# The last pass of a two-FFN, one-attention block: value products, gates and sums tile by tile

## The chip, the cores and the metric

The kernel runs on the 8 cores of one Trainium2 chip. Each core works on 4 of the 32 sequences and exchanges nothing with the others. The metric is the device time of the slowest core in microseconds (us), the median over several runs. Engines are named as in the profile: PE is TensorE (PEld its weight loads), DVE is VectorE, ACT is ScalarE, POOL is GpSimd, SP is SyncE, which issues the stores; DVEq and SPq are the queues of instructions in front of an engine.

## The reference

Input x is 32 x 512 x 256 in fp32. Three steps each add to x:

```python
x = x + 0.5 * ffn(layernorm(x), W_r, W_k, W_v, mu_r, mu_k)
x = x + attn(layernorm(x), Wq, Wk, Wv, Wo, bo)
x = x + 0.5 * ffn(layernorm(x), W_r, W_k, W_v, mu_r, mu_k)

def ffn(x, ...):
    x_prev = x shifted by one position, zeros first
    xr = mu_r * x + (1 - mu_r) * x_prev
    xk = mu_k * x + (1 - mu_k) * x_prev
    r = sigmoid(xr @ W_r.T)
    k_act = relu(xk @ W_k.T) ** 2
    return r * (k_act @ W_v.T)
```

The attention has 16 heads of 16 channels, with a softmax over the scores that are summed over all positions.

## The kernel before

A core has B = 4 sequences of S = 512 positions, which lie in SBUF as T = 4 tiles of 128 positions on partitions and C = 256 channels; `res[b]` holds x and takes each step's sum. There are eight FFN passes, `FFNS`, numbered q = 0 to 7: 0 to 3 are the first FFN of the four sequences, 4 to 7 the second. Pass 7 is the last of all, for sequence 3, and pass 6 the one in front of it, for sequence 2. Buffers of a pass alternate by q % 2.

Each product is made to nearly full fp32 precision out of three products: both operands are split into a high part (`_h`, rounded) and a low part (`_l`, the rest). For a product "high" means the high part of the data with both parts of the weight, "low" the low part of the data with the high part of the weight. In a pass: `k_high`, `k_low` give k; ScalarE makes relu and twice the square (`square_high` for the high part, `square` in fp32); `act_low` (line 243) on VectorE subtracts the two for the low part. `r_high` and `r_low` give r, for which `mix_low` (line 236) has made the low part of the mixed input. `make_gate` (line 591) takes tanh of r/2 into `gate`. `v_high` and `v_low` (lines 330 and 338) give v in PSUM. `apply_gate` (line 728) makes (gate + 1) x v on VectorE, and `add_ffn` (line 274) adds that to `res`, on VectorE or GpSimd as `ADD_BY` says. SP stores the parts of `res` in order (line 298) as soon as their sum is made.

PSUM has four areas, `ps_a` to `ps_d`, of two banks each; two tiles of 256 channels fill a bank. `PSUM` says which product uses which area and what has to be done first. In pass 7 r lies in `ps_a` and v in `ps_c`; v of pass 6 lies in `ps_b`; `ps_d` serves the attention alone, which is over by then.

A pass is cut into `PARTS`: two halves of two tiles for passes 0 to 6; for pass 7 the first half and then the two tiles of the second half, for gate, sum and store. The order of every engine is written out by hand, as one list of calls for each. They end, before the change, with:

```python
# tensor
r_high(7, 0); r_high(7, 1); r_low(7); v_high(7, 0); v_low(7, 0); v_high(7, 1)
v_low(7, 1)
# scalar
make_gate(6); square(7); make_gate(7)
# vector
act_low(dve, 6); apply_gate(6, 0); mix_low(dve, 7, "r")
act_low(dve, 7); apply_gate(6, 1); add_ffn(dve, 6, 0); apply_gate(7, 0); add_ffn(dve, 7, 0)
apply_gate(7, 1); apply_gate(7, 2); add_ffn(dve, 7, 1); add_ffn(dve, 7, 2)
# gpsimd
mix_low(pool, 6, "r"); add_ffn(pool, 6, 1)
```

Engines wait for each other by semaphores (`Signal`, `wait_ge`); the waits stand ahead of the instruction that needs them, in the order of the code.

Of the kernel before, what the change touches and what calls it, by code (L numbers as in the profile page):

```python
# [20 lines left out]
ACT = mybir.ActivationFunctionType  # L21
# [3 lines left out]
P = 128  # L25
# [9 lines left out]
NORM_A_BY = ["dve", "dve", "act", "dve", "dve", "dve", "act", "act"]  # L35
MIX_LOW_BY = {"k": ["dve", "pool", "dve", "pool", "pool", "pool", "dve", "dve"], "r": ["pool", "pool", "pool", "pool", "pool", "pool", "pool", "dve"]}
ACT_LOW_BY = ["dve", "dve", "dve", "dve", "dve", "dve", "dve", "dve"]
ADD_BY = ["dve", "dve", "pool", "pool", "pool", "dve", "dve", "pool", "dve", "dve", "dve", "dve", "dve", "pool", "dve", "dve", "dve"]
BIAS_BY = ["pool", "pool", "pool", "pool"]
HEADS_HIGH_BY = ["act", "dve", "act", "dve"]  # L40

# [12 lines left out]
def shared_at(signals, by, i, k=None):  # L54

    return signals[by[i]].at(by[:i].count(by[i]), k)


def macaron(nc, x, f_wk, f_wr, f_wv, wk, wo, wq, wv, mu_in, bo_in, masks, out):
    B, S, C = x.shape  # L60
    T = S // P
    N = C // P
# [7 lines left out]
    HALVES = [slice(h * T // 2, (h + 1) * T // 2) for h in range(2)]  # L70
    TILES = [range(T)[half] for half in HALVES]

    PARTS = [HALVES] * (2 * B - 1) + [[HALVES[0], slice(T - 2, T - 1), slice(T - 1, T)]]

    x_t = x.rearrange("b (t p) c -> b p t c", p=P)
    out_t = out.rearrange("b (t p) c -> b p t c", p=P)
# [1 line left out]
    with ExitStack() as ctx:  # L78
# [4 lines left out]
        def signal(name, per=1):  # L83
            return Signal(ctx.enter_context(nc.semaphore(name)), per)
# [61 lines left out]
        def tok(ps):  # L146
            return ps[:, :].rearrange("p (t c) -> p t c", t=T)
# [154 lines left out]
        def _(pe):  # L302
# [22 lines left out]
            def tokens_high(ps, w_h, w_l, src_h, tiles=range(T), chunks=range(N)):  # L325

                for t in tiles:
                    for c in chunks:
                        for k, wp in enumerate((w_h, w_l)):
                            pe.matmul(tok(ps)[:, t, :], src_h[:, c, t * P:(t + 1) * P], wp[:, c, :],  # L330
                                      start=(t % 2 == 0 and c == 0 and k == 0), stop=False, skip_group_check=True)

            def tokens_low(ps, w_h, src_l, halves, halves_done):

                for half in halves:
                    for t in range(T)[half]:
                        for c in range(N):
                            done = pe.matmul(tok(ps)[:, t, :], src_l[:, c, t * P:(t + 1) * P], w_h[:, c, :],  # L338
                                             start=False, stop=(c == N - 1), skip_group_check=True)
                    done.then_inc(halves_done.sem, 1)  # L340
# [37 lines left out]
            def v_high(q, h):  # L378

                ps, freed = PSUM["v", q]  # L380
                if freed:
                    pe.wait_ge(*freed)
                pe.wait_ge(*act_h_made.at(q))
                pe.wait_ge(*w_low_made["fv"].at(0))
                tokens_high(ps, WH["fv"], WL["fv"], act_h[q % 2], TILES[h])

            def v_low(q, h):
                pe.wait_ge(*shared_at(act_l_made, ACT_LOW_BY, q))
                tokens_low(PSUM["v", q][0], WH["fv"], act_l[q % 2], [HALVES[h]], v_done)

            def gram(b):

# [118 lines left out]
            v_high(5, 1); v_low(5, 1); turn_f(7, 0); turn_f(7, 1); k_high(6, 0); k_high(6, 1); k_low(6)  # L511
            k_high(7, 0); k_high(7, 1); k_low(7); r_high(6, 0); r_high(6, 1); r_low(6); v_high(6, 0); v_high(6, 1)
            v_low(6, 0); v_low(6, 1); r_high(7, 0); r_high(7, 1); r_low(7); v_high(7, 0); v_low(7, 0); v_high(7, 1)
            v_low(7, 1)

        @block.scalar
        def _(act):
# [40 lines left out]
            def mix_high(q, j, c):  # L558

                s = q % 2  # L560
                act.wait_ge(*mixed[j].at(q, c + 1))
                if q >= 2:
                    act.wait_ge(*(k_done if j == "k" else r_done).at(q - 2))
                act.activation(mix_h[s][j][:, c, :], mix[s][j][:, c, :], ACT.Copy).then_inc(mixed_h[j].sem, 1)  # L564
# [9 lines left out]
            def square_high(q):  # L574

                if q >= 2:
                    act.wait_ge(*v_done.at(q - 2))
                act.wait_ge(*relu_made.at(q))
                act.activation(act_h[q % 2][:, :, :], act_k[q % 2][:, :, :], ACT.Square).then_inc(act_h_made.sem, 1)  # L579

            def square(q):
                act.activation(act_k[q % 2][:, :, :], act_k[q % 2][:, :, :], ACT.Square).then_inc(act_made.sem, 1)  # L582

            def make_gate(q):

                act.wait_ge(*r_done.at(q))
                if q >= 2:
                    for h in range(2):
                        act.wait_ge(*shared_at(added, ADD_BY, 2 * (q - 2) + h))
                ps = PSUM["r", q][0]  # L590
                act.activation(gate[q % 2][:, :, :], tok(ps), ACT.Tanh, scale=0.5).then_inc(gate_made.sem, 1)  # L591

            def gram_high(b):

# [66 lines left out]
            scale(6, "r", 1); make_gate(5); normalize_f(7, 1); mix_high(6, "k", 1); mix_high(6, "r", 0)  # L661
            mix_high(6, "r", 1); scale(7, "k", 0); scale(7, "k", 1); mix_high(7, "k", 0); mix_high(7, "k", 1)
            relu(6); scale(7, "r", 0); scale(7, "r", 1); square_high(6); relu(7); square(6); mix_high(7, "r", 0)
            mix_high(7, "r", 1); square_high(7); make_gate(6); square(7); make_gate(7)

        @block.vector
        def _(dve):
# [53 lines left out]

            def apply_gate(q, h):
                tiles = PARTS[q][h]
                dve.wait_ge(*gate_made.at(q))
                dve.wait_ge(*v_done.at(q, min(h, 1) + 1))
                ps = PSUM["v", q][0]
                part = gate[q % 2][:, tiles, :]
                dve.scalar_tensor_tensor(out=part, in0=part, scalar=1.0, in1=tok(ps)[:, tiles, :],  # L728
                                         op0=ALU.add, op1=ALU.mult).then_inc(gated.sem, 1)

            def gram_low(b):
# [71 lines left out]
            def add_attention(b, h):  # L803
# [3 lines left out]
                ps = PSUM["o", b][0]  # L807
                dve.tensor_tensor(res[b][:, half, :], tok(ps)[:, half, :], res[b][:, half, :], ALU.add).then_inc(x2_made.sem, 1)

            dve.memset(minus_half[:, :], -0.5).then_inc(halves_set.sem, 1)  # L810
            stats("1", 0, 0); stats("1", 0, 1); moments("1", 0); one_less_mu(); normalize_f(0, 0); stats("1", 1, 0)
            stats("1", 1, 1); mix_prev(0, "k", 0); mix_prev(0, "k", 1); moments("1", 1); mix_low(dve, 0, "k")
# [25 lines left out]
            apply_gate(5, 0); mix_low(dve, 6, "k"); apply_gate(5, 1); mix_prev(7, "k", 0); mix_prev(7, "k", 1)  # L838
            mix_low(dve, 7, "k"); add_ffn(dve, 4, 0); add_ffn(dve, 4, 1); add_ffn(dve, 5, 0); add_ffn(dve, 5, 1)
            mix_prev(7, "r", 0); mix_prev(7, "r", 1); act_low(dve, 6); apply_gate(6, 0); mix_low(dve, 7, "r")  # L840
            act_low(dve, 7); apply_gate(6, 1); add_ffn(dve, 6, 0); apply_gate(7, 0); add_ffn(dve, 7, 0)
            apply_gate(7, 1); apply_gate(7, 2); add_ffn(dve, 7, 1); add_ffn(dve, 7, 2)

        @block.gpsimd
        def _(pool):
            def set_heads():

                pool.wait_ge(constants_in.sem, 16)
                pool.tensor_copy(head_of_all[:, :, :], head_of.unsqueeze(1).to_broadcast([P, GROUP, H])).then_inc(heads_set.sem, 1)

            def root(n, b):

                by = NORM_A_BY[2 * b:2 * b + 2] if n == "a" else NORM_BY[2 * pass_of(n, b):2 * pass_of(n, b) + 2]
                if "act" in by:
                    pool.wait_ge(*moment[n].at(b))
                    pool.tensor_scalar(neg_mean[n, b][:, :], mean_var[n, b][:, :, 0], -1.0, None, ALU.mult).then_inc(neg_mean_made[n, b].sem, 1)  # L856
                pool.wait_ge(*var_made[n].at(b))
                pool.tensor_tensor(rstd[n, b][:, :], var[n, b][:, :], minus_half[:, :], ALU.pow).then_inc(rstd_made[n].sem, 1)  # L858
                if "act" in by:
                    pool.wait_ge(*rstd_made[n].at(b))  # L860
                    pool.wait_ge(*neg_mean_made[n, b].at(0))
                    pool.tensor_tensor(shift[n, b][:, :], neg_mean[n, b][:, :], rstd[n, b][:, :], ALU.mult).then_inc(shift_made[n, b].sem, 1)  # L862

            pool.memset(blank[:, :], 0.0).then_inc(blank_set.sem, 1)  # L864
            pool.wait_ge(halves_set.sem, 1)
            root("1", 0); split_low(pool, "fk"); root("1", 1); split_low(pool, "fv"); set_heads(); mix_low(pool, 0, "r")
            root("1", 2); mix_low(pool, 1, "k"); mix_low(pool, 1, "r"); root("a", 0); split_low(pool, "k")
            root("1", 3); add_ffn(pool, 1, 0); add_ffn(pool, 1, 1); mix_low(pool, 2, "r"); root("a", 1)
            add_bias(pool, 0); add_bias(pool, 1); add_ffn(pool, 2, 0); mix_low(pool, 3, "k"); mix_low(pool, 3, "r")
            root("2", 0); root("a", 2); mix_low(pool, 4, "k"); add_bias(pool, 2); add_ffn(pool, 3, 1); root("a", 3)  # L870
            mix_low(pool, 4, "r"); add_bias(pool, 3); root("2", 1); root("2", 2); mix_low(pool, 5, "k")
            mix_low(pool, 5, "r"); root("2", 3); mix_low(pool, 6, "r"); add_ffn(pool, 6, 1)

# [39 lines left out]
```

## Time and profile before

| | |
|---|---|
| time, median of 3 runs | 152.10 us (151.89 to 152.32) |
| the profiled execution: its own time | 151.54 us |
| the profiled execution: span of the slowest core (7) | 150.0 us |
| spans of the 8 cores | 146.9 to 150.0 us |
| granted TensorE clock, by core | 0.995 to 1.000 of full speed |
| busy: PE, DVE, ACT, POOL | 141.0, 120.7, 101.1, 65.8 us |

The span runs from the first to the last instruction of a core, and all times inside it are counted from its start. The own time of the profiled execution is 1.5 us more than its span. A row of a timeline gives the start, the length of one instruction or of several of a kind in a row, the engine, the line of the kernel, the operation, what it writes and reads, the count (x2), and in brackets how long the engine sat idle before and who ended that. Neighbours on an engine can overlap by about 0.1 us, as the length of one contains the way of its results into memory.

### The profile page before, as it was taken

How to read it: one execution, taken by the hardware profiler on the slowest of the kernel's cores; microseconds unless marked ns; L12 is line 12 of the kernel's file. 1: busy time of each engine (PE TensorE's matmuls, PEld its weight loads, DVE VectorE, ACT ScalarE, POOL GpSimd, SP SyncE). 2: the span in 40 equal slices, each digit the busy share in tenths (PEclk: the TensorE clock that was granted, in tenths of full speed). 3: DMA queues.
4: the chain of work that ended last, by engine and by line, in shares of the span. 5: the costliest groups of instructions: out<-in, count | busy, mean ns of one | idle time of the engine just before them, and what ended most of it. 6: DMA issues, size and time to landing. Idle time of an engine off the chain costs nothing.

```text
span 150.0 us, 3621 instructions; the slowest of 8 cores (146.9 to 150.0 us)
## 1 busy us (share of the span) xinstructions
PE 141.0 (94%) x1038; PEld 132.2 (88%) x1038; DVE 120.7 (80%) x276; ACT 101.1 (67%) x173; POOL 65.8 (44%) x61
## 2 busy tenths in 40 slices
PE   6967899999999999989999999999999999999990
PEld 6957589899979999979999998999988999889990
DVE  0169999998985979996988989789887799988674
ACT  2127999999895996205993167694587977799520
POOL 1052768574575660983309637900063603700040
PEclk9999999999999999999999999999999999999999
DMA  2999500000000000000000000000000000007015
GB/s 66 220 339 308 184 11 2 0 4 0 0 2 0 4 2 0 2 4 0 0 4 0 0 2 4 0 0 0 4 2 0 0 7 0 0 26 258 0 70 210
DMA packets 5825, 6.52 MB, mean 43 GB/s; under 512 B 560, under 2 KB 4912, under 8 KB 5808
## 3 DMA queue, kind: packets, MB, share of 16 engines
q1 hardware_dynamic: 5248, 5.90, 12.5%
q10 hardware_dynamic: 560, 0.40, 1.2%
q8 instruction: 9, 0.15, 0.4%
q14 instruction: 8, 0.07, 0.2%
HBM read 4.20 MB, written 2.10 MB: 42 GB/s over the span
## 4 chain that ended last, share of the span: by engine, by line
PE 82%; ACT 4%; DMA 4%; DVE 4%; issue 3%; POOL 1%; DVEq 0%; ACTq 0%; POOLq 0%
PE ps_c L330 12%; PE ps_a L330 11%; PE ps_d L344 8%; PE ps_d L400 7%; PE ps_c L338 6%; PE ps_a L338 6%; PE ps_c L315 5%; PE ps_b L307 4%; DMA res<-in_x 4%; PE ps_b L330 4%; PE ps_a L466 3%; PE ps_b L338 3%; PE ps_c L321 2%; PE ps_a L307 2%; PE ps_b L315 2%
## 5 line engine op out<-in xcount | busy, mean ns | idle before, releaser
L274 POOL TENSOR_TENSOR res<-res,gate 128x512 f32<-128x512 f32 x5 | 7.1, 1421 | 21.1 <-DVE gate L728 21.1
L682 DVE BATCH_NORM_STATS2 stats<-res 128x6 f32<-128x256 f32 x32 | 11.4, 411 | 5.9 <-DMA res<-in_x 5.8
L856 POOL TENSOR_SCALAR neg_mean<-mean_var 128x4 f32<-128x4 f32 x8 | 1.9, 232 | 29.4 <-DVE mean_var L688 29.4
L528 ACT ACTIVATE z_f<-res,shift,rstd 128x256 f32<-128x256 f32 x22 | 11.8, 596 | 2.6 <-POOL shift L862 2.6
L236 POOL TENSOR_TENSOR mix0r_l<-mix0r,mix0r_h 128x1024 fp32r<-128x1024 f32 x4 | 10.0, 2506 | 3.9 <-ACT mix0r_h L564 3.9
L489 PE MATMUL ps_d<-blank 128*128 128x128 f32 x74 | 10.1, 304 | 1.4 <-POOL blank L864 1.4
L400 PE MATMUL ps_d<-z_a 128*128 128x256 f32 (+1 forms) x64 | 11.3, 329 | 0.1
L400 PEld LDWEIGHTS ps_d<-z_a 128*128 128x128 f32 x64 | 10.0, 190 | 1.4 <-issue 0.5
L489 PEld LDWEIGHTS ps_d<-blank 128*128 128x128 f32 x74 | 9.9, 219 | 1.4 <-issue 1.4
L266 POOL TENSOR_TENSOR res<-res,bo_all 128x1024 f32<-128x1024 f32 x4 | 9.5, 2384 | 2.8 <-ACT z_a L528 2.8
L243 DVE TENSOR_TENSOR act_l<-act_k,act_h 128x1024 fp32r<-128x1024 f32 x8 | 9.7, 1214 | 1.3 <-ACT act_k L582 1.3
L236 POOL TENSOR_TENSOR mix1r_l<-mix1r,mix1r_h 128x1024 fp32r<-128x1024 f32 x3 | 8.0, 2655 | 4.8 <-ACT mix1r_h L564 4.8
L274 DVE TENSOR_TENSOR res<-res,gate 128x512 f32<-128x512 f32 (+1 forms) x12 | 9.5, 823 | 0.2
L624 ACT ACTIVATE prob<-ps_d,low 128x16 f32<-128x16 f32 x4 | 1.1, 275 | 11.2 <-DVE low L764 11.2
L579 ACT ACTIVATE act_h<-act_k 128x1024 fp32r<-128x1024 f32 x8 | 8.5, 1062 | 0.1
L582 ACT ACTIVATE act_k<-act_k 128x1024 f32<-128x1024 f32 x8 | 8.5, 1065 | 0.0
L858 POOL TENSOR_TENSOR rstd<-var,minus_half 128x4 f32<-128x4 f32 x8 | 8.3, 1037 | 0.2
L330 PE MATMUL ps_c<-w_fv_h,act_h 128*128 128x256 f32 x32 | 8.2, 289 | 0.0
L330 PE MATMUL ps_c<-w_fv_l,act_h 128*128 128x256 f32 x32 | 8.0, 282 | 0.0
L591 ACT ACTIVATE gate<-ps_a 128x1024 f32<-128x1024 f32 x5 | 5.1, 1023 | 3.5 <-PE ps_a L338 3.5
L236 POOL TENSOR_TENSOR mix1k_l<-mix1k,mix1k_h 128x1024 fp32r<-128x1024 f32 x3 | 7.2, 2396 | 0.0
L307 PE MATMUL ps_b<-constants,z_f 128*128 128x128 f32 x48 | 6.9, 275 | 0.0
(219 smaller groups left out, 508.5 us busy)
## 6 DMA issues: line engine op xcount, KB each, us to landing
res<-in_x SPq DMA_DIRECT2D x7, 256.0 KB, 7.7
out<-res SPq DMA_DIRECT2D x7, 256.0 KB, 2.7
res<-in_x ACTq DMA_DIRECT2D x1, 256.0 KB, 6.2
w_fk<-in_f_wk SPq DMA_DIRECT2D x1, 256.0 KB, 6.6
w_fr<-in_f_wr SPq DMA_DIRECT2D x1, 256.0 KB, 8.5
w_fv<-in_f_wv SPq DMA_DIRECT2D x1, 256.0 KB, 8.0
w_k<-in_wk SPq DMA_DIRECT2D x1, 256.0 KB, 8.1
wq_d<-in_wq SPq DMA_DIRECT2D x1, 256.0 KB, 8.9
```

The costliest lines, as they stand in the source:

```text
L236: eng.tensor_tensor(mix_l[s][j][:, :, :], mix[s][j][:, :, :], mix_h[s][j][:, :, :].bitcast(F32), ALU.subtract).then_inc(mixed_l[j][MIX_LOW ...
L243: eng.tensor_tensor(act_l[s][:, :, :], act_k[s][:, :, :], act_h[s][:, :, :].bitcast(F32), ALU.subtract).then_inc(act_l_made[ACT_LOW_BY[q]] ...
L274: eng.tensor_tensor(stream, stream, gate[q % 2][:, part, :], ALU.add).then_inc(added[ADD_BY[2 * q + h]].sem, 1)
L307: done = pe.transpose(ps[:, c * S + t * P:c * S + (t + 1) * P], z[:, t, c * P:(c + 1) * P], ident)
L315: pe.matmul(chan(ps)[:, d, :], wp[:, c, d * P:(d + 1) * P], src_h[:, c, :], start=(c == 0 and k == 0), stop=False, skip_group_check=True)
L330: pe.matmul(tok(ps)[:, t, :], src_h[:, c, t * P:(t + 1) * P], wp[:, c, :], start=(t % 2 == 0 and c == 0 and k == 0), stop=False, skip_grou ...
L338: done = pe.matmul(tok(ps)[:, t, :], src_l[:, c, t * P:(t + 1) * P], w_h[:, c, :], start=False, stop=(c == N - 1), skip_group_check=True)
L344: done = pe.matmul(out, lhs, rhs, start=(start and i == 0), stop=(stop and i == len(terms) - 1), skip_group_check=True)
L400: done = pe.matmul(out, za[:, columns.start:columns.start + P], za[:, columns], start=(t == 0 and columns.start == 0), stop=(t == T - 1), ...
L489: pe.matmul(ps_d[:, 0:P], blank[:, :], blank[:, :], start=True, stop=True)
L528: act.activation(z[:, t, :], res[b][:, t, :], ACT.Identity, scale=rstd[n, b][:, t:t + 1], bias=shift[n, b][:, t:t + 1]).then_inc(made.sem, 1)
L682: dve.bn_stats(stats_of[n, b][:, t, :], res[b][:, t, :]).then_inc(stat[n].sem, 1)
```

## The change

The change touches the end of the program alone.

- Pass 7 is cut into four parts of one tile each, for value products, gate, sum and store. `v_high(7, t)` and `v_low(7, t)` now make one tile; the second tile of each half goes to `ps_d` and no longer to `ps_c`, so that no two tiles that follow each other share a bank.
- The tanh of pass 7 is made in two halves, and the first waits for the first half of r alone.
- ScalarE copies the residual of sequence 3 half by half into `ps_b`, once the gates of pass 6 have read v there (`keep_last`); the last four sums (`add_last`) read it from PSUM, not from SBUF, and wait for that copy as well as for their gate.
- `add_ffn(6, 0)` goes from VectorE to GpSimd, so that both sums of pass 6 are made there.
- SP issues four stores of 128 KB for pass 7, where there were one of 256 KB and two of 128 KB.

```diff
-ADD_BY = ["dve", "dve", "pool", "pool", "pool", "dve", "dve", "pool", "dve", "dve", "dve", "dve", "dve", "pool", "dve", "dve", "dve"]
+ADD_BY = ["dve", "dve", "pool", "pool", "pool", "dve", "dve", "pool", "dve", "dve", "dve", "dve", "pool", "pool", "dve", "dve", "dve", "dve"]
...
-    PARTS = [HALVES] * (2 * B - 1) + [[HALVES[0], slice(T - 2, T - 1), slice(T - 1, T)]]
+    PARTS = [HALVES] * (2 * B - 1) + [[slice(t, t + 1) for t in range(T)]]
...
+        LAST = 2 * B - 1
+
+        def value(q, tiles):
+
+            alone = q == LAST and tiles.start % 2 == 1
+            return tok(ps_d if alone else PSUM["v", q][0])[:, tiles, :]
...
-                tokens_high(ps, WH["fv"], WL["fv"], act_h[q % 2], TILES[h])
+                if q < LAST:
+                    tokens_high(ps, WH["fv"], WL["fv"], act_h[q % 2], TILES[h])
+                    return
+                tile = act_h[q % 2][:, :, h * P:(h + 1) * P]
+                product(value(q, PARTS[q][h])[:, 0, :], [(tile[:, c, :], w[:, c, :]) for c in range(N) for w in (WH["fv"], WL["fv"])],
+                        stop=False)
...
+                tile = act_l[q % 2][:, :, h * P:(h + 1) * P]
+                product(value(q, PARTS[q][h])[:, 0, :], [(tile[:, c, :], WH["fv"][:, c, :]) for c in range(N)],
+                        start=False).then_inc(v_done.sem, 1)
...
-            v_low(7, 1)
+            v_low(7, 1); v_high(7, 2); v_low(7, 2); v_high(7, 3); v_low(7, 3)
...
-            def make_gate(q):
-
-                act.wait_ge(*r_done.at(q))
+            def make_gate(q, h=None):
+
+                half = slice(0, T) if h is None else HALVES[h]
+                act.wait_ge(*r_done.at(q, None if h is None else h + 1))
...
-                act.activation(gate[q % 2][:, :, :], tok(ps), ACT.Tanh, scale=0.5).then_inc(gate_made.sem, 1)
+                act.activation(gate[q % 2][:, half, :], tok(ps)[:, half, :], ACT.Tanh, scale=0.5).then_inc(gate_made.sem, 1)
+
+            def keep_last(h):
+
+                act.wait_ge(*gated.at(LAST - 1, h + 1))
+                ps = PSUM["v", LAST - 1][0]
+                act.activation(tok(ps)[:, HALVES[h], :], res[B - 1][:, HALVES[h], :], ACT.Copy).then_inc(kept_made.sem, 1)
...
-            mix_high(7, "r", 1); square_high(7); make_gate(6); square(7); make_gate(7)
+            mix_high(7, "r", 1); square_high(7); make_gate(6); square(7); keep_last(0)
+            make_gate(7, 0); make_gate(7, 1); keep_last(1)
...
-                dve.wait_ge(*gate_made.at(q))
-                dve.wait_ge(*v_done.at(q, min(h, 1) + 1))
-                ps = PSUM["v", q][0]
+                dve.wait_ge(*gate_made.at(q, h // 2 + 1 if q == LAST else 1))
+                dve.wait_ge(*v_done.at(q, h + 1))
                 part = gate[q % 2][:, tiles, :]
-                dve.scalar_tensor_tensor(out=part, in0=part, scalar=1.0, in1=tok(ps)[:, tiles, :],
+                dve.scalar_tensor_tensor(out=part, in0=part, scalar=1.0, in1=value(q, tiles),
...
+            def add_last(h):
+
+                tiles = PARTS[LAST][h]
+                dve.wait_ge(*gated.at(LAST, h + 1))
+                dve.wait_ge(*kept_made.at(h // 2))
+                ps = PSUM["v", LAST - 1][0]
+                dve.tensor_tensor(res[B - 1][:, tiles, :], gate[LAST % 2][:, tiles, :], tok(ps)[:, tiles, :],
+                                  ALU.add).then_inc(added["dve"].sem, 1)
...
-            act_low(dve, 7); apply_gate(6, 1); add_ffn(dve, 6, 0); apply_gate(7, 0); add_ffn(dve, 7, 0)
-            apply_gate(7, 1); apply_gate(7, 2); add_ffn(dve, 7, 1); add_ffn(dve, 7, 2)
+            act_low(dve, 7); apply_gate(6, 1); apply_gate(7, 0); add_last(0); apply_gate(7, 1)
+            add_last(1); apply_gate(7, 2); add_last(2); apply_gate(7, 3); add_last(3)
...
-            mix_low(pool, 5, "r"); root("2", 3); mix_low(pool, 6, "r"); add_ffn(pool, 6, 1)
+            mix_low(pool, 5, "r"); root("2", 3); mix_low(pool, 6, "r"); add_ffn(pool, 6, 0); add_ffn(pool, 6, 1)
```

## Rows read from the trace of the kernel before

**Rows 1.** The page, part 4: the chain that ended last, by engine.

```profile
PE 82%; ACT 4%; DMA 4%; DVE 4%; issue 3%; POOL 1%; DVEq 0%; ACTq 0%; POOLq 0%
```

**Rows 2.** The chain in order of time, near its end: start, length, what.

```profile
145.72 0.49 PE ps_c L338 x4
```

**Rows 3.** Timeline of PE: low products of r, first and last of v.

```profile
142.19 1.12 PE L338 MATMUL ps_a<-w_fr_h,mix1r_l 128*128 128x256 f32 x8
143.15 0.28 PE L330 MATMUL ps_c<-w_fv_h,act_h 128*128 128x256 f32 x1
...
145.55 0.64 PE L338 MATMUL ps_c<-w_fv_h,act_l 128*128 128x256 f32 x4
```

**Rows 4.** Timeline of DVE from 140 us to its last instruction.

```profile
140.02 0.69 DVE L728 SCALAR_TENSOR_TENSOR gate<-gate,ps_b 128x512 f32<-128x512 f32 x1 [1.75 <-ACT gate L591]
140.63 1.22 DVE L236 TENSOR_TENSOR mix1r_l<-mix1r,mix1r_h 128x1024 fp32r<-128x1024 f32 x1
141.76 1.22 DVE L243 TENSOR_TENSOR act_l<-act_k,act_h 128x1024 fp32r<-128x1024 f32 x1
142.90 0.68 DVE L728 SCALAR_TENSOR_TENSOR gate<-gate,ps_b 128x512 f32<-128x512 f32 x1
143.50 0.68 DVE L274 TENSOR_TENSOR res<-res,gate 128x512 f32<-128x512 f32 x1
144.86 0.69 DVE L728 SCALAR_TENSOR_TENSOR gate<-gate,ps_c 128x512 f32<-128x512 f32 x1 [0.68 <-PE ps_c L338]
145.65 0.69 DVE L274 TENSOR_TENSOR res<-res,gate 128x512 f32<-128x512 f32 x1
146.30 0.75 DVE L728 SCALAR_TENSOR_TENSOR gate<-gate,ps_c 128x256 f32<-128x256 f32 x2
146.97 0.75 DVE L274 TENSOR_TENSOR res<-res,gate 128x256 f32<-128x256 f32 x2
```

**Rows 5.** Timeline of SP: the last two stores being issued.

```profile
147.46 0.34 SPq L298 DMA_DIRECT2D out<-res  x1
...
147.90 0.38 SPq L298 DMA_DIRECT2D out<-res  x1
```

**Rows 6.** Timeline of ACT and POOL at the end: last tanh, last sum.

```profile
143.52 1.02 ACT L591 ACTIVATE gate<-ps_a 128x1024 f32<-128x1024 f32 x1 [2.73 <-PE ps_a L338]
143.72 1.61 POOL L274 TENSOR_TENSOR res<-res,gate 128x512 f32<-128x512 f32 x1 [12.62 <-DVE gate L728]
```

**Rows 7.** ACT by line and form: count, busy us, mean ns of one, idle before.

```profile
L619 ACT ACTIVATE gram_k<-ps_d 128x512 f32<-128x512 f32 x4 | 2.4, 600 | 5.8 <-PE ps_d L344 5.7
```

**Rows 8.** DVE by line and form, from 120 us: gates of 256 columns.

```profile
L728 DVE SCALAR_TENSOR_TENSOR gate<-gate,ps_c 128x256 f32<-128x256 f32 x2 | 0.8, 418 | 0.0
```

**Rows 9.** Timeline of POOL and DVE between 60 and 67 us.

```profile
60.30 1.30 POOL L274 TENSOR_TENSOR res<-res,gate 128x512 f32<-128x512 f32 x1 [4.69 <-DVE gate L728]
61.56 2.39 POOL L236 TENSOR_TENSOR mix1k_l<-mix1k,mix1k_h 128x1024 fp32r<-128x1024 f32 x1
63.91 2.83 POOL L236 TENSOR_TENSOR mix1r_l<-mix1r,mix1r_h 128x1024 fp32r<-128x1024 f32 x1
...
61.65 2.85 DVE L274 TENSOR_TENSOR res<-res,gate 128x512 f32<-128x512 f32 x1
...
65.08 0.67 DVE L808 TENSOR_TENSOR res<-ps_c,res 128x512 f32<-128x512 f32 x1
```

**Rows 10.** Timeline of DVE: an instruction with two waits, the late one first.

```profile
115.02 0.69 DVE L796 CAST heads_t_h<-heads_t 128x1024 fp32r<-128x1024 f32 x1 [0.17 <-DVE heads_t L791]
```

**Rows 11.** Timeline of DVE, POOL and PE, 10 to 13 us; one DVE pair at 126.

```profile
10.44 1.71 DVE L694 TENSOR_SCALAR z_f<-res,mean_var,rstd 128x256 f32<-128x256 f32 x2 [1.19 <-POOL rstd L858]
...
10.69 1.31 POOL L258 TENSOR_TENSOR w_fk_l<-w_fk,w_fk_h 128x512 fp32r<-128x512 f32 x1
...
12.30 1.07 PE L307 MATMUL ps_a<-constants,z_f 128*128 128x128 f32 x7 [0.97 <-DVE z_f L694]
...
126.39 0.73 DVE L694 TENSOR_SCALAR z_f<-res,mean_var,rstd 128x256 f32<-128x256 f32 x2
```

More of the change, by code:

```diff
@@ L180, in macaron @@
         act_l_made = {e: signal(f"act_l_made_{e}") for e in ("dve", "pool")}
+        kept_made = signal("kept_made")
         gate_made, gated = signal("gate_made"), signal("gated", 2)
@@ L384, in v_high @@
                 pe.wait_ge(*w_low_made["fv"].at(0))
-                tokens_high(ps, WH["fv"], WL["fv"], act_h[q % 2], TILES[h])
+                if q < LAST:
[4 more added lines that the diff above has]
+                        stop=False)
             def v_low(q, h):
                 pe.wait_ge(*shared_at(act_l_made, ACT_LOW_BY, q))
-                tokens_low(PSUM["v", q][0], WH["fv"], act_l[q % 2], [HALVES[h]], v_done)
+                if q < LAST:
+                    tokens_low(PSUM["v", q][0], WH["fv"], act_l[q % 2], [HALVES[h]], v_done)
+                    return
+                tile = act_l[q % 2][:, :, h * P:(h + 1) * P]
+                product(value(q, PARTS[q][h])[:, 0, :], [(tile[:, c, :], WH["fv"][:, c, :]) for c in range(N)],
+                        start=False).then_inc(v_done.sem, 1)
             def gram(b):
@@ L582, in square @@
                 act.activation(act_k[q % 2][:, :, :], act_k[q % 2][:, :, :], ACT.Square).then_inc(act_made.sem, 1)
-            def make_gate(q):
-                act.wait_ge(*r_done.at(q))
+            def make_gate(q, h=None):
+                half = slice(0, T) if h is None else HALVES[h]
+                act.wait_ge(*r_done.at(q, None if h is None else h + 1))
                 if q >= 2:
-                    for h in range(2):
-                        act.wait_ge(*shared_at(added, ADD_BY, 2 * (q - 2) + h))
+                    for k in range(2):
+                        act.wait_ge(*shared_at(added, ADD_BY, 2 * (q - 2) + k))
                 ps = PSUM["r", q][0]
-                act.activation(gate[q % 2][:, :, :], tok(ps), ACT.Tanh, scale=0.5).then_inc(gate_made.sem, 1)
+                act.activation(gate[q % 2][:, half, :], tok(ps)[:, half, :], ACT.Tanh, scale=0.5).then_inc(gate_made.sem, 1)
[3 more added lines that the diff above has]
+                act.activation(tok(ps)[:, HALVES[h], :], res[B - 1][:, HALVES[h], :], ACT.Copy).then_inc(kept_made.sem, 1)
             def gram_high(b):
```

## The prediction

> **What bounds the kernel now.** I read the page's chain first, then the chain in order of time, then the timeline of each engine over the last ten microseconds, because the change touches nothing earlier. By engine the chain lies on PE for 82% of the span [rows 1]. In order of time it stays on PE until the last product of the last pass is done at 146.21 us [rows 2]; from there it is VectorE (DVE) and then a store [rows 4, 5]. So before 146.2 the reader has to ask what delays PE, and after it how long DVE and the store take.
>
> PE in the last pass: the low gate products `r_low(7)` start at 142.19, the value products at 143.15, and the last four start at 145.55 and end at 146.19 [rows 3]. From 143.15 to 146.19 lie 24 matmuls, one per 0.12 us, and a last one of 0.28 us (143.15 + 23 x 0.12 + 0.28 = 146.19). DVE around it [rows 4]: gate of pass 6, first half, 140.02 to 140.71; `mix_low(7)` to 141.85; `act_low(7)` to 142.98; gate of pass 6, second half, to 143.58; sum `add_ffn(6, 0)` to 144.18; then idle until PE has the first half of v, 144.86. After that come a gate and a sum of 512 columns and two gates and two sums of 256; the last sum ends at 146.97 + 0.75 = 147.72. SP issues the last two stores at 147.46 and 147.90 [rows 5], and the span ends 2.1 us after the second, at 150.0. What follows the last value product on DVE is thus 1.5 us, and it is this that the tile-by-tile tail is about.
>
> **The parts with one answer.** PE runs the same 24 value matmuls in the order tile 0 high, tile 0 low, tile 1 and so on: nothing added. Tile t is done at 143.15 + (6t + 5) x 0.12 + 0.28, that is 144.03, 144.75, 145.47, 146.19, and DVE can start 0.11 later each time (146.19 to 146.30 in [rows 3, 4]). Tanh in halves: half 0 of `r_low(7)` is done at 142.19 + 3 x 0.12 + 0.28 = 142.83; ScalarE starts 0.21 after its product (143.31 to 143.52 in [rows 3, 6]) and takes 0.60 for 512 columns out of PSUM [rows 7], so it ends at 143.64, ahead of tile 0 at 144.14. Half 1 is ready at about 144.2, and tile 2 wants it at 146.0. Cost nothing. The two residual copies: `keep_last(0)` fits into ScalarE's 2.73 us of idle time before its last tanh [rows 6]; `keep_last(1)` comes after that tanh and the gate of pass 6, second half, and is wanted by the third sum, over 1.5 us later in every case below. No row shows ScalarE writing PSUM; at half or at twice 0.60 it stays under that cover. Nothing, either way. Stores: one of 256 KB becomes two of 128 KB; SP issues one in 0.34 to 0.38 us [rows 5], less than the 0.9 us between sums.
>
> **The four last tiles on DVE.** Before, the last pass had gate 0.69, sum 0.69, two gates in 0.75, two sums in 0.75 [rows 4]. After, it has four gates and four sums of 256 columns, 0.42 us each [rows 8]; the sum out of PSUM should cost the same, since one of 512 columns takes 0.67 [rows 9] against 0.69 from SBUF [rows 4]. Each sum now needs the gate right ahead of it. With one wait that costs 0.10 us (145.55 to 145.65 in [rows 4]). `add_last` has two waits, the late one first; the cast that follows a transpose with two waits in that order started 0.17 after it [rows 10]. I take 0.17 and keep 0.10 as the other end. Two instructions that don't depend on each other overlap by 0.09 (0.75 for two of 0.42). So one tile takes 0.42 + 0.17 + 0.42 - 0.09 = 0.92 us, more than PE's 0.72 for a tile: DVE, not PE, sets the pace. From the start of the first gate to the end of the last sum: 3 x 0.92 + 1.01 = 3.77 us (3 x 0.85 + 0.94 = 3.49 with 0.10).
>
> If nothing else moved, the first gate would start at 144.14, the last sum end at 147.91, and SP issue 0.07 later (146.97 + 0.42 = 147.39 to 147.46 in [rows 4, 5]) at 147.98, against 147.90: 0.1 us worse. The finer tail gives back what the earlier start wins.
>
> **The sum of pass 6 on GpSimd.** `add_ffn(6, 0)` leaves DVE, where it filled 0.68 us of which the idle time behind it would have had room: no gain. On GpSimd it starts when its gate is done, 0.14 us behind it (143.58 to 143.72 in [rows 4, 6]), so at 140.71 + 0.14 = 140.85, in the middle of DVE's two splits. These read two tensors from SBUF each, and here the trace shows the two engines shutting each other out. A DVE sum of two SBUF tensors issued at 61.65, 0.09 us behind a GpSimd subtraction, took 2.85 us, not 0.69 [rows 9]: it ended 0.55 after the GpSimd instruction and so did its work from 0.13 before that one's end. The other way round, GpSimd's sum at 143.72, 0.22 behind a DVE sum, took 1.61 us where the same sum alone took 1.30 [rows 6, 9]: its work began at 144.03, 0.15 before the DVE sum ended. A DVE sum with one input in PSUM ran its normal 0.67 beside GpSimd [rows 9], so the new last sums are free of this.
>
> At 140.85 DVE's `mix_low(7)` has run for 0.22, so GpSimd waits for it until 141.85 - 0.14 = 141.71. Then DVE has `act_low(7)` next, at 141.76, and the question is who goes first. The nearest row is the start of the kernel [rows 11]: DVE runs two normalizations back to back from 10.44, GpSimd issues a subtraction at 10.69, during the first; GpSimd took its normal 1.31, and DVE's pair 1.71 where an undisturbed pair takes 0.73, with PE idle 0.97 us for it. So the engine that waits gets in between. I take that: GpSimd works from 141.71 to 143.01, `act_low(7)` from 142.88 to 144.10, not to 142.98. The Trainium skill (page "SBUF — State Buffer", section "Who interferes with whom") speaks against the change in the same way: a VectorE instruction with two SBUF inputs and a GpSimd instruction that reads SBUF exclude each other, and whoever issues first keeps the other out for its whole length. By that rule the time is the forecast below; the trace agrees, with 2.85 for 0.69 us.
>
> What is queued behind `act_low(7)`: on PE `v_low(7, 0)` and everything after it; on DVE the second gate of pass 6, then the tiles. PE's first matmul comes 0.15 behind DVE (12.15 to 12.30 in [rows 11]): 144.25; tile 0 is done at 144.25 + 0.12 + 0.28 = 144.65, DVE starts on it at 144.76; the second gate of pass 6 has ended by then (144.02 + 0.68 = 144.70). The four tiles take 3.77: 148.53. SP issues at 148.60, against 147.90: **0.70 us later**. PE is done at 144.25 + 19 x 0.12 + 0.28 = 146.81, ahead of DVE's last tile (144.76 + 3 x 0.92 = 147.52). The store of pass 6, second half, slips to about 146.2; but the last store, of 128 KB as before, stands 0.92 us behind the one ahead of it, where it stood 0.44 behind [rows 5], so I let it land as before, 2.1 us before the end of the span.
>
> The profiled execution: span 150.0 + 0.7 = 150.7; with the 1.5 us that its own time of 151.54 has around the span, 152.2. The median of the runs, 152.10, lies 0.56 above that execution, so the forecast is 152.1 + 0.7 = **152.8 us**. With a gap of 0.10 it is 0.42 later, not 0.70: 152.5.
>
> **The rivals.**
> First, GpSimd does not get in between: DVE keeps both splits together and GpSimd works from 142.84 on. For it: the lock comes free only 0.05 us before DVE's next start. Against: [rows 11]. Then only the tail counts: 0.1 later, or with a gap of 0.10 us 0.2 earlier (144.14 + 3.49 + 0.07 = 147.70): 151.9 to 152.2, no change that shows.
> Second, the tail does what it says: DVE keeps up with PE and ends one gate and one sum behind the last product: 146.30 + 0.42 + 0.10 + 0.42 + 0.07 = 147.31, 0.6 earlier, 151.5, faster. It needs a pace of 0.72 us a tile and no shut-out. Against: the rows give 0.85 at the least.
> Third, GpSimd gets in ahead of `mix_low(7)`, so `r_low(7)` waits too: the split ends at 142.15 - 0.13 + 1.22 = 143.24, PE starts it at 143.39 and the value products at 144.35, tile 0 is at DVE at 145.34, the last issue is at 149.2: 1.3 later, 153.4. Against: DVE starts 0.22 ahead of GpSimd's issue, as in the pair at 143.50 and 143.72 [rows 4, 6], where DVE went first.
>
> **How the numbers follow.** Forecast 0.69, first rival 0.20, second 0.05, third 0.06. This measurement can tell about 0.3%, 0.46 us: slower means over 152.56, faster under 151.64. The forecast gives about 0.54 to slower and 0.15 to no change, as its end with the gap of 0.10 lies inside the bound; the first rival is no change but for 0.01; so faster 0.06, same 0.34, slower 0.60. The range of 152.0 to 153.1 holds the forecast with both gaps, the larger part of the first rival and the spread of the runs (0.2 each way); the other two are left out.
>
> **What would show it.** In the timeline after: `act_low(7)` on DVE some 2.3 us long, with GpSimd's new sum beside it at 1.30 plus its wait (about 2.2 us); PE idle some 0.6 us ahead of `v_low(7, 0)`; sums 0.17 behind their gates and tiles 0.92 apart; the last issue near 148.6 on the same clock. The prediction is wrong if `act_low(7)` stays at 1.22, if the tiles come 0.72 apart, or if the span's start differs.

## The result, and the profile after

The change made the kernel slower: 152.98 us against 152.13 (medians of 17 runs each), a ratio of 1.0059 with a 95% interval of 1.0040 to 1.0079, that is 0.6 to 1.2 us. Forecast were 152.8 us, 0.7 more than before. The ratio, like those further down, leaves out the few executions in a slower state, which comes with either kernel.

The profiled execution has a span of 151.34 us on its slowest core, core 1, which makes 1.37 us more than before (149.97). Nearly half of that arises ahead of anything that was changed: `r_low(7)` starts at 142.84 on this core, and at 142.19 before [rows 3]. Of these 0.65 us, 0.23 are there when VectorE starts on the first x that has been loaded (7.21 against 6.98). In the stretch behind that, the granted clock of this core fell to the lower level, 1.2 GHz: from 10.12 on, PE had run a single product, and the seven that came next took 1.73 us, where they took 1.07 before [rows 11]:

```profile
12.52 1.73 PE L315 MATMUL ps_a<-constants,z_f 128*128 128x128 f32 x7 [0.97 <-DVE z_f L720]
```

The windows show the clock. Their columns are the length, the busy time of PE, PEld, DVE, ACT and POOL with the number of instructions, then the clock as a share of 2.4 GHz, the DMA share and GB/s. After:

```profile
10.00:15.00 5.00, 2.90 (x15) 2.65 (x14) 3.73 (x7) 2.43 (x5) 2.02 (x3) 0.74 1.03 316
```

and before, on its slowest core, at 2.4 GHz, with PE busy nearly as little:

```profile
10.00:15.00 5.00, 3.00 (x24) 2.83 (x24) 4.27 (x8) 3.14 (x6) 1.80 (x3) 1.00 1.05 310
```

The clock isn't needed for a late start: core 5 of the execution after stayed at 2.4 GHz in that window and started `r_low(7)` at 142.72, and the 8 cores before started it anywhere from 139.11 to 142.19. What follows is therefore counted from `r_low(7)`. Timeline of DVE after, from the split that GpSimd now runs into to the last sum; it answers to [rows 4]:

```profile
140.67 0.69 DVE L753 SCALAR_TENSOR_TENSOR gate<-gate,ps_b 128x512 f32<-128x512 f32 x1 [1.75 <-ACT gate L610]
141.28 1.22 DVE L244 TENSOR_TENSOR mix1r_l<-mix1r,mix1r_h 128x1024 fp32r<-128x1024 f32 x1
142.41 2.32 DVE L251 TENSOR_TENSOR act_l<-act_k,act_h 128x1024 fp32r<-128x1024 f32 x1
144.65 0.68 DVE L753 SCALAR_TENSOR_TENSOR gate<-gate,ps_b 128x512 f32<-128x512 f32 x1
145.46 0.42 DVE L753 SCALAR_TENSOR_TENSOR gate<-gate,ps_c 128x256 f32<-128x256 f32 x1
146.05 0.42 DVE L841 TENSOR_TENSOR res<-gate,ps_b 128x256 f32<-128x256 f32 x1 [0.17 <-ACT ps_b L616]
146.39 0.41 DVE L753 SCALAR_TENSOR_TENSOR gate<-gate,ps_d 128x256 f32<-128x256 f32 x1
146.98 0.42 DVE L841 TENSOR_TENSOR res<-gate,ps_b 128x256 f32<-128x256 f32 x1 [0.17 <-DVE gate L753]
...
148.82 0.42 DVE L841 TENSOR_TENSOR res<-gate,ps_b 128x256 f32<-128x256 f32 x1 [0.17 <-DVE gate L753]
```

`act_low(7)` takes 2.32 us, where it took 1.22. The last four tiles take 149.24 - 145.46 = 3.78 us, one every 0.92 or 0.93, each sum 0.17 behind its gate. (The first sum's wait is put down to a copy that ended at 146.02; by the code it needs only the first copy, done at 142.05, and its gate, done at 145.88.) The other engines, answering to [rows 6], with GpSimd first:

```profile
141.50 2.14 POOL L282 TENSOR_TENSOR res<-res,gate 128x512 f32<-128x512 f32 x1 [9.75 <-DVE gate L753]
145.47 1.29 POOL L282 TENSOR_TENSOR res<-res,gate 128x512 f32<-128x512 f32 x1 [1.83 <-DVE gate L753]
...
141.45 0.60 ACT L616 ACTIVATE ps_b<-res 128x512 f32<-128x512 f32 x1
143.69 1.09 ACT L610 ACTIVATE gate<-ps_a 128x512 f32<-128x512 f32 x2 [1.63 <-PE ps_a L346]
```

GpSimd's new sum starts 0.22 behind `mix_low(7)`, ends at 143.64, and `act_low(7)` ends 1.09 after that, so each of the two waited for the one ahead of it. PE, answering to [rows 3]:

```profile
142.84 1.12 PE L346 MATMUL ps_a<-w_fr_h,mix1r_l 128*128 128x256 f32 x8
...
144.88 0.47 PE L352 MATMUL ps_c<-w_fv_h,act_l 128*128 128x256 f32 x2 [0.44 <-DVE act_l L251]
...
147.20 0.40 PE L352 MATMUL ps_d<-w_fv_h,act_l 128*128 128x256 f32 x2
```

The chain in order of time now goes through the split, where before it stayed on PE to the last product [rows 2]:

```profile
142.41 2.33 DVE act_l L251
144.74 0.14 issue
144.88 0.47 PE ps_c L352 x2
145.35 0.83 PE ps_d L352 x6
```

SP, answering to [rows 5]:

```profile
148.40 0.33 SPq L306 DMA_DIRECT2D out<-res  x1
...
149.32 0.33 SPq L306 DMA_DIRECT2D out<-res  x1
```

The last store is issued 149.32 - 142.84 = 6.48 after the start of `r_low(7)`; before, 147.90 - 142.19 = 5.71. It is 0.77 us later, and lands in 2.0 us instead of 2.1.

### The profile page after: what moved, and what is told of

It reads as the page before. It is cut to its first block, busy times and chain, and to the rows that moved or that the text cites. A ratio compares the mean times of both kernels' runs of the same rounds, so it can differ in the third digit from the quotient of the medians.

```text
span 151.3 us, 3648 instructions; the slowest of 8 cores (148.6 to 151.3 us)
## 1 busy us (share of the span) xinstructions
PE 142.8 (94%) x1038; PEld 134.3 (89%) x1038; DVE 121.6 (80%) x277; ACT 102.4 (68%) x176; POOL 67.6 (45%) x62
## 2 busy tenths in 40 slices
DMA packets 5841, 6.52 MB, mean 43 GB/s; under 512 B 576, under 2 KB 4928, under 8 KB 5824
## 4 chain that ended last, share of the span: by engine, by line
PE 80%; DVE 6%; DMA 4%; issue 4%; ACT 2%; POOL 1%; DVEq 0%; ACTq 0%; POOLq 0%
PE ps_c L338 10%; PE ps_a L338 9%; PE ps_d L352 9%; PE ps_d L418 7%; PE ps_c L346 6%; PE ps_a L346 5%; PE ps_c L323 4%; PE ps_b L315 4%; DMA res<-in_x 4%; PE ps_b L323 3%; PE ps_a L315 3%; PE ps_a L484 3%; PE ps_b L338 3%; PE ps_c L329 2%; PE ps_b L346 2%
## 5 line engine op out<-in xcount | busy, mean ns | idle before, releaser
L282 POOL TENSOR_TENSOR res<-res,gate 128x512 f32<-128x512 f32 x6 | 8.9, 1488 | 20.0 <-DVE gate L753 20.0
L507 PE MATMUL ps_d<-blank 128*128 128x128 f32 x74 | 11.5, 330 | 1.4 <-POOL blank L898 1.4
L507 PEld LDWEIGHTS ps_d<-blank 128*128 128x128 f32 x74 | 11.4, 247 | 1.4 <-issue 1.4
L251 DVE TENSOR_TENSOR act_l<-act_k,act_h 128x1024 fp32r<-128x1024 f32 x8 | 10.8, 1354 | 1.3 <-ACT act_k L600 1.3
L282 DVE TENSOR_TENSOR res<-res,gate 128x512 f32<-128x512 f32 x8 | 7.3, 958 | 0.1
L610 ACT ACTIVATE gate<-ps_a 128x1024 f32<-128x1024 f32 (+1 forms) x6 | 5.2, 881 | 2.4 <-PE ps_a L346 2.4
L644 ACT ACTIVATE gram_k<-ps_d 128x512 f32<-128x512 f32 x4 | 2.4, 599 | 5.8 <-PE ps_d L352 5.7
L338 PE MATMUL ps_c<-w_fv_h,act_h 128*128 128x256 f32 x24 | 6.2, 290 | 0.0
```

The lines of the kernel that those rows point to most:

```text
L251: eng.tensor_tensor(act_l[s][:, :, :], act_k[s][:, :, :], act_h[s][:, :, :].bitcast(F32), ALU.subtract).then_inc(act_l_made[ACT_LOW_BY[q]] ...
L282: eng.tensor_tensor(stream, stream, gate[q % 2][:, part, :], ALU.add).then_inc(added[ADD_BY[2 * q + h]].sem, 1)
L507: pe.matmul(ps_d[:, 0:P], blank[:, :], blank[:, :], start=True, stop=True)
```

## The experiments

From the start of `r_low(7)` to the last sum, the cores of an execution agree to 0.03 us. The end of the span, when the last store has landed, differs between them by 0.04 to 0.06 us, and in the four interleaved kernels by 0.10 to 0.35. The times of whole runs of one kernel differ by 1 to 2 us. So each experiment has a ratio with its interval, of runs on one chip, and the end of its program by the trace. Both columns of times start at the weight loads of `r_low(7)` (0.12 us ahead of its products) and are medians over the 8 cores of the profiled execution.

| kernel | last sum ends, us | span ends, us | ratio to before (95%) |
|---|---|---|---|
| before | 5.65 | 7.89 | |
| the change | 6.52 | 8.61 | 1.0059 (1.0040 to 1.0079) |
| first sum of pass 6 back on VectorE | 5.86 | 7.93 | 1.0015 (0.9984 to 1.0047) |
| before, only that sum on GpSimd | 5.94 | 8.21 | 1.0003 (0.9979 to 1.0028) |
| GpSimd's sums behind `act_low(7)` | 5.86 | 7.94 | 1.0018 (0.9991 to 1.0044) |
| waits of the last sums swapped | 6.26 | 8.32 | 1.0052 (1.0022 to 1.0082) |
| sums behind `act_low(7)`, no copies | 6.52 | 8.59 | 1.0056 (1.0034 to 1.0078) |
| interleaved | 5.31 | 7.82 | 1.0016 (0.9989 to 1.0044) |
| interleaved, last store by ScalarE | 5.31 | 7.72 | 0.9981 (0.9961 to 1.0001) |
| interleaved, sum on VectorE | 5.31 | 7.58 | 0.9995 (0.9969 to 1.0021) |
| the last two together | 5.31 | 7.50 | 0.9974 (0.9950 to 0.9998) |

The code below shows only what is new against the kernels named, and leaves out the entry of `ADD_BY`, which follows wherever that sum moves.

**One part undone: the sum back on VectorE.**

```diff
-            act_low(dve, 7); apply_gate(6, 1); apply_gate(7, 0); add_last(0); apply_gate(7, 1)
+            act_low(dve, 7); apply_gate(6, 1); add_ffn(dve, 6, 0); apply_gate(7, 0); add_last(0); apply_gate(7, 1)
...
-            mix_low(pool, 6, "r"); add_ffn(pool, 6, 0); add_ffn(pool, 6, 1)
+            mix_low(pool, 6, "r"); add_ffn(pool, 6, 1)
```

> The changed kernel with one part undone: the first sum of pass 6 is back on VectorE, behind the second gate of pass 6. Theory (the two engines shut each other out at the SBUF inputs): act_low(7) is back from 2.3 to 1.2 us, PE no longer idles ahead of v_low(7, 0), and only the tail of four tiles is left, 0.1 us worse than before: ratio to before 1.000 to 1.001. Rival (the tile-by-tile tail, with its two banks, its copies on ScalarE and its four stores, is what costs): still 0.7 to 0.9 us over before, ratio 1.005 to 1.006.

Its timeline of DVE:

```profile
141.66 1.22 DVE L251 TENSOR_TENSOR act_l<-act_k,act_h 128x1024 fp32r<-128x1024 f32 x1
...
144.03 0.42 DVE L753 SCALAR_TENSOR_TENSOR gate<-gate,ps_c 128x256 f32<-128x256 f32 x1
...
147.40 0.42 DVE L841 TENSOR_TENSOR res<-gate,ps_b 128x256 f32<-128x256 f32 x1 [0.17 <-DVE gate L753]
```

The split is back at 1.22, and the span ends 0.04 later than before (7.93 against 7.89), though the last sum is 0.21 later: the last store no longer waits behind another one's issue, which had held it by 0.10, and lands in 2.00 us instead of 2.07. The rival falls: tail, banks, copies and four stores together cost 0.04 us at the end. The rest of the 0.71 us goes with the place of this one sum. The ratio alone would not show this, as its interval reaches up to 1.0047.

**One part alone: the kernel before, with that sum on GpSimd.**

```diff
-            act_low(dve, 7); apply_gate(6, 1); add_ffn(dve, 6, 0); apply_gate(7, 0); add_ffn(dve, 7, 0)
+            act_low(dve, 7); apply_gate(6, 1); apply_gate(7, 0); add_ffn(dve, 7, 0)
...
-            mix_low(pool, 6, "r"); add_ffn(pool, 6, 1)
+            mix_low(pool, 6, "r"); add_ffn(pool, 6, 0); add_ffn(pool, 6, 1)
```

> The kernel before with one part of the change alone: the first sum of pass 6 on GpSimd. Theory: act_low(7) takes 2.3 us here too. PE has eight high products ahead of v_low(7, 0), so it waits 0.1 us only; but the second sum of pass 6 then comes 1.1 us later on GpSimd and shuts out VectorE's first sum of pass 7, which reads two SBUF tensors: the last sum ends some 0.3 us later than before, ratio 1.002. Rival (the sum is free on GpSimd, the tail costs): act_low(7) at 1.2 us, ratio 1.000.

Its timelines of GpSimd and of DVE:

```profile
140.91 2.14 POOL L274 TENSOR_TENSOR res<-res,gate 128x512 f32<-128x512 f32 x1 [9.73 <-DVE gate L728]
144.88 1.29 POOL L274 TENSOR_TENSOR res<-res,gate 128x512 f32<-128x512 f32 x1 [1.83 <-DVE gate L728]
...
141.81 2.32 DVE L243 TENSOR_TENSOR act_l<-act_k,act_h 128x1024 fp32r<-128x1024 f32 x1
...
145.89 0.83 DVE L274 TENSOR_TENSOR res<-res,gate 128x512 f32<-128x512 f32 x1
```

Both shut-outs are there: the split at 2.32, and the first sum of pass 7 at 0.83, not 0.69, as it waits for GpSimd's second. The span ends 0.32 later by the trace, as expected. The ratio cannot tell 0.3 us from nothing. The same collision costs 0.3 us in the old tail and 0.7 in the new: in the old one PE has eight high products to do ahead of the low ones, in the new one four.

**Is it GpSimd, or ScalarE's copy that runs at the same time?**

```diff
-            mix_low(pool, 6, "r"); add_ffn(pool, 6, 0); add_ffn(pool, 6, 1)
+            mix_low(pool, 6, "r"); pool.wait_ge(*shared_at(act_l_made, ACT_LOW_BY, LAST))
+            add_ffn(pool, 6, 0); add_ffn(pool, 6, 1)
```

> The changed kernel whole, but GpSimd waits for act_low(7) before it makes the first sum of pass 6; the sum stays on GpSimd and the residual copies on ScalarE stay where they are. Theory: act_low(7) takes 1.2 us, GpSimd's sum 1.3 us beside gates that read one SBUF tensor, ratio 1.000 to 1.001. Rival (act_low(7) is long because ScalarE copies the residual into PSUM at the same time): act_low(7) stays at 2.3 us, ratio 1.005.

Its timelines of DVE, ScalarE and GpSimd:

```profile
141.15 1.22 DVE L244 TENSOR_TENSOR mix1r_l<-mix1r,mix1r_h 128x1024 fp32r<-128x1024 f32 x1
...
142.28 1.22 DVE L251 TENSOR_TENSOR act_l<-act_k,act_h 128x1024 fp32r<-128x1024 f32 x1
...
141.33 0.60 ACT L616 ACTIVATE ps_b<-res 128x512 f32<-128x512 f32 x1
...
143.71 2.54 POOL L282 TENSOR_TENSOR res<-res,gate 128x512 f32<-128x512 f32 x2 [12.08 <-DVE act_l L251]
```

The copy stands where it stood, beside the splits, and they take 1.22 each. GpSimd's two sums take 2.54 us together, beside VectorE's gates and sums that read one input from PSUM. The span ends at 7.94, 0.05 later than before. So it is GpSimd's sum beside the splits, and not the copy.

**Without the copies.** Here ScalarE makes no copies, and the last sums read the residual from SBUF again, with the one wait for their gate; the sums on GpSimd wait for `act_low(7)`, as above.

```diff
-                dve.wait_ge(*kept_made.at(h // 2))
-                ps = PSUM["v", LAST - 1][0]
-                dve.tensor_tensor(res[B - 1][:, tiles, :], gate[LAST % 2][:, tiles, :], tok(ps)[:, tiles, :],
+                dve.tensor_tensor(res[B - 1][:, tiles, :], gate[LAST % 2][:, tiles, :], res[B - 1][:, tiles, :],
```

> The changed kernel with GpSimd's sums behind act_low(7), but without the two residual copies into PSUM: the last sums read the residual from SBUF, so with the gate two inputs of theirs lie in SBUF. Theory (two SBUF inputs are what shuts the engines out): the first of them comes while GpSimd makes its second sum, and waits some 0.9 us for its end: 0.7 to 0.8 us slower than before, ratio 1.005. Rival (the copies are worth nothing): as with GpSimd's wait alone or 0.2 us faster, one wait being gone, ratio 0.999 to 1.002.

Its timelines of GpSimd and of DVE:

```profile
142.97 2.54 POOL L282 TENSOR_TENSOR res<-res,gate 128x512 f32<-128x512 f32 x2 [12.08 <-DVE act_l L251]
...
144.45 1.34 DVE L839 TENSOR_TENSOR res<-gate,res 128x256 f32<-128x256 f32 x1
145.72 0.41 DVE L753 SCALAR_TENSOR_TENSOR gate<-gate,ps_d 128x256 f32<-128x256 f32 x1
146.23 0.43 DVE L839 TENSOR_TENSOR res<-gate,res 128x256 f32<-128x256 f32 x1
```

The first sum takes 1.34 us, not 0.42: it waits 0.92 for GpSimd's second sum (which ended at 145.51), and the span ends 0.70 later than before. The copies do what they are for: with GpSimd at work beside them, they are worth 0.65 us (8.59 against 7.94). The change protected its last sums and put the same collision on the splits.

**The gap between a gate and its sum.**

```diff
-                dve.wait_ge(*gated.at(LAST, h + 1))
                 dve.wait_ge(*kept_made.at(h // 2))
+                dve.wait_ge(*gated.at(LAST, h + 1))
```

> The changed kernel with the two waits of each last sum in the other order: the wait for the residual copy, long satisfied, first, and the wait for the gate last. Theory (the wait behind the late one costs its own 0.06 us): the sums start 0.10 to 0.11 behind their gates, not 0.17, and the tail from first gate to last sum takes 3.5 us, not 3.8: 0.25 us faster than the change, ratio to before 1.003 to 1.004. Rival (0.17 is what a sum with an input in PSUM needs behind its gate): gap and time stay as in the change.

Its timeline of DVE, second tile:

```profile
147.66 0.42 DVE L753 SCALAR_TENSOR_TENSOR gate<-gate,ps_d 128x256 f32<-128x256 f32 x1
148.19 0.42 DVE L841 TENSOR_TENSOR res<-gate,ps_b 128x256 f32<-128x256 f32 x1
```

The gap is 0.11, not 0.17, and the last sum ends 0.26 earlier than with the change (6.26 against 6.52). So the 0.06 belong to the wait that stands behind the late one. A sum with an input in PSUM needs no more behind its gate than one without: in the kernel without copies, with one wait, the gap was 0.10.

**Can the tail be made to pay?** The sums stand behind the next tile's gate; GpSimd's sums wait, and the wait for the gate comes last, as above.

```diff
-            act_low(dve, 7); apply_gate(6, 1); apply_gate(7, 0); add_last(0); apply_gate(7, 1)
-            add_last(1); apply_gate(7, 2); add_last(2); apply_gate(7, 3); add_last(3)
+            act_low(dve, 7); apply_gate(6, 1); apply_gate(7, 0); apply_gate(7, 1); add_last(0)
+            apply_gate(7, 2); add_last(1); apply_gate(7, 3); add_last(2); add_last(3)
```

> The changed kernel with GpSimd's sums behind act_low(7), the wait for the gate last, and the last eight instructions of VectorE in another order: each sum stands behind the gate of the next tile (gate 0, gate 1, sum 0, gate 2, sum 1, gate 3, sum 2, sum 3). Theory (the gap between a gate and its own sum sets VectorE's pace, and takes back what the earlier start wins): no gap is left, two instructions take 0.67 us, less than PE's 0.72 for a tile, so the last gate starts 0.1 us behind the last product and the last sum ends 0.3 us earlier than before, the last store is issued 0.4 us earlier: ratio to before 0.997. Rival (other costs of the tail, stores or copies, hold it): ratio 1.000 to 1.002, as with GpSimd's wait alone.

Its timelines of DVE and SP, the ends:

```profile
147.05 0.42 DVE L753 SCALAR_TENSOR_TENSOR gate<-gate,ps_d 128x256 f32<-128x256 f32 x1
147.39 0.74 DVE L841 TENSOR_TENSOR res<-gate,ps_b 128x256 f32<-128x256 f32 x2
...
146.56 0.37 SPq L306 DMA_DIRECT2D out<-res  x1
...
148.51 0.40 SPq L306 DMA_DIRECT2D out<-res  x1
```

and its windows, where the last two numbers are the share of the DMA engines and GB/s:

```profile
148.00:149.00 1.00, 0.00 (x0) 0.00 (x0) 0.13 (x1) 0.00 (x0) 0.00 (x0) 1.00 0.99 339
```

Half of the expectation held. VectorE keeps up with PE, and the last sum ends 0.34 earlier than before. But the span ends only 0.07 earlier, and the ratio shows no gain: I had missed the stores. Since GpSimd makes both sums of pass 6 one after the other, and late, the second store of pass 6 goes out at 146.56, and from there SP issues one store after the other, 0.47 to 0.51 us apart; the last waits 0.38 behind its sum (148.13 to 148.51), and the DMA engines are full, at 0.99. So of the 0.34, 0.20 go in the issue of the last store, which comes 0.13 earlier than before, and 0.05 as it lands in 2.12 us instead of 2.07.

**The stores.** Two kernels take these apart: one lets ScalarE issue the last store, which SP then leaves out; the other takes the first sum of pass 6 back to VectorE and drops GpSimd's wait for `act_low(7)`, so that GpSimd starts on the second as soon as its gate is done.

```diff
+            act.wait_ge(*shared_at(added, ADD_BY, 2 * LAST + T - 1))
+            act.dma_start(out_t[B - 1][:, T - 1:T, :], res[B - 1][:, T - 1:T, :]).then_inc(x_stored.sem, 16)
```

> The interleaved kernel with the store of the last tile issued by ScalarE instead of SP. Theory: the last two sums end 0.33 us apart and SP issues one store in 0.34, so the last store waits some 0.05 us at most: no difference that can be measured. Rival (the issue of four stores by one queue holds the end): 0.1 to 0.3 us faster than the interleaved kernel.

```diff
-            act_low(dve, 7); apply_gate(6, 1); apply_gate(7, 0); apply_gate(7, 1); add_last(0)
+            act_low(dve, 7); apply_gate(6, 1); add_ffn(dve, 6, 0); apply_gate(7, 0); apply_gate(7, 1); add_last(0)
```

> As the interleaved kernel, but the first sum of pass 6 stays on VectorE as before, behind the second gate of pass 6, and GpSimd makes the second alone. Theory: VectorE has idle time for that sum before the first tile is there, so the time is that of the interleaved kernel, ratio 0.997. Rival (the sum on GpSimd is worth something once it shuts nothing out): 0.1 us or more slower than the interleaved kernel.

With ScalarE's store the span ends 0.10 earlier than with the interleaving alone, so the queue had held the end, against what I expected; that is the rival's lower end. The store is issued 0.30 earlier, though, and lands in 2.33 us instead of 2.12: most of what the queue gave was lost behind it, where the DMA engines were still full (0.97 and 0.96 in the two microseconds from 147 to 149). With the sum on VectorE the span ends 0.24 earlier. That is neither of what was expected: the sum on VectorE is not equal but better. The second store of pass 6 goes out 0.40 sooner there, and the last one waits 0.16 behind its sum, not 0.38. Neither ratio alone tells its kernel from before.

**Both.** The two edits above together:

> The two things that helped the end, together: the interleaved kernel with the first sum of pass 6 on VectorE, and the store of the last tile issued by ScalarE. Theory (the last sums end 0.35 us earlier than before, and what held the interleaved kernel were stores that came too close behind each other, because GpSimd's two sums made those of pass 6 late): from the start of r_low(7) to the end of the span 7.5 us, against 7.9 before and 7.6 with the first of the two alone; ratio to before 0.997. Rival (the DMA engines are full at the end whoever issues): 7.6 us, as without ScalarE's store.

Its timelines of DVE and of ScalarE's queue, the ends:

```profile
146.94 0.74 DVE L845 TENSOR_TENSOR res<-gate,ps_b 128x256 f32<-128x256 f32 x2
...
147.76 0.35 ACTq L694 DMA_DIRECT2D out<-res  x1
```

The last store is issued 0.08 behind its sum (146.94 + 0.74 = 147.68), and the span ends at 7.50, as the theory had it. That is only 0.08 less than with the sum on VectorE alone; six of the eight cores end by 7.52, before the earliest of that kernel (7.53). The ratio is 0.9974 (0.9950 to 0.9998): about 0.4 us faster than before by either measure, and the only one of these kernels whose interval lies under 1.

## Why the prediction was right, and where it was not

**GpSimd's sum against the splits** held. Forecast were 141.71 to 143.01 for the sum's work, and 2.3 us for `act_low(7)`; measured 2.14 us with its wait, and 2.32. Undoing it, delaying it and doing it alone all agree. The rule of the Trainium skill (page "SBUF — State Buffer", section "Who interferes with whom"), that a VectorE instruction with two SBUF inputs and a GpSimd instruction that reads SBUF keep each other out, agrees with 2.32 for 1.22 us here and with 1.34 for 0.42 without the copies. So does its other half, that a VectorE instruction with at most one SBUF input, outside the modes in which it takes up the shared ports as well, is free of this: the last sums take 0.42 beside GpSimd. One tensor from SBUF is not always enough to be safe: the normalization that was held in [rows 11] reads one tensor and two scalars per partition. Whether it ran in such a mode no run here shows.

**Who goes first** was the open point, and was taken from the pair at the start of the kernel [rows 11]. That row bore on it only loosely: GpSimd's subtraction hardly waited there (1.31 us, where the same sum on GpSimd takes 1.30 alone [rows 9]), and the pair on VectorE were no splits. Here GpSimd waited 0.85 us, by an estimate from its two sums (2.14 - 1.29); so its work began at 142.35 (143.64 - 1.29), and `act_low(7)` was issued at 142.41, 0.06 later. GpSimd went first on all 8 cores. The first and the third rival fall, and with tiles 0.92 apart the second.

**The tail** came out at 3.78 us against 3.77. The gap of 0.17 was read from one cast [rows 10]; that its reason is the second wait was shown only by swapping the two.

**The sum**: the last store was forecast 0.70 later, and is issued 0.78 later; the span ends 0.71 later, both by the medians of the cores. That the span is so near the forecast is luck, as two small misses cancel in it: 0.08 in the issue and 0.07 in the landing (2.01 us instead of 2.07). For the first, PE started `v_low(7, 0)` 0.15 behind the split, as forecast, but its first two matmuls took 0.47 us, not 0.40, so tile 0 reached VectorE 0.73 behind the split and not 0.66. I had written that PE would idle 0.6 us; the profile shows 0.44 us of idle time, since the products in front of the gap run on into it, and 0.6 is the delay.

**The stores** are the step whose reason was weak. I let the last store land as before, as it stands 0.92 us behind the one ahead of it. It landed in 2.0 us. But the stores ahead of it kept the DMA engines full from 148 to 149, at 341 GB/s:

```profile
148.00:149.00 1.00, 0.00 (x0) 0.00 (x0) 0.83 (x3) 0.00 (x0) 0.00 (x0) 1.00 1.00 341
```

That is a row of the windows after. Here the last store, issued at 149.32, came behind that stretch; in the interleaved kernel the stores took back most of the gain. That four stores cost nothing was thus right for this tail alone.

What stays open: why `r_low(7)` starts up to 3 us apart on the cores of one execution, and why the granted clock falls early on in some. Both happen ahead of anything that was changed.

## What to carry to other kernels

Before an elementwise instruction moves to GpSimd, look at what VectorE runs in that stretch and who waits for it: not whether it is busy, but where its inputs lie. Held here were instructions with two tensors from SBUF, and in [rows 11] one with a single tensor; those with one of their two inputs in PSUM were not. Look also at what one instruction of an engine waits for from the one right ahead of it: that cost 0.11 us from end to start here, 0.17 with a second wait behind it. With 0.17 the finer tail ended its sums later than the old one (5.86 against 5.65), and with another instruction between each pair earlier (5.31). With 0.11 and no such instruction it would be 5.60, an estimate from 5.86 and the 0.26 that the swapped waits gave; that kernel was not run. And count the stores of a finer tail with the work that feeds them: here making the earlier parts' stores sooner moved the end of the span by 0.24 us, and the finer tail without that by 0.07.

## What the runs showed that I had not expected

An instruction that waits can get in between two others that stand back to back on the other engine: GpSimd's sum came in between two splits on all 8 cores, with 0.06 us to spare by the estimate above. A second wait that is long satisfied costs 0.06 us if it stands behind the late one, and nothing that shows if it stands ahead of it. And a last sum 0.21 us later (the sum back on VectorE) moved the end of the span by 0.04, as the last store then stood alone: here the end of the program was set by the last stores together, not by the last sum.
